# Feed-forward steps of a Mamba-2 block: activation loads, residual loads and x additions in another order

## The chip, the cores and the metric

The kernel runs on one core of a Trainium2 chip. The metric is device time in microseconds (us) of one execution, lower is better. The kernel before takes 1127.0 us (median of three runs, 1125.57 to 1128.95). A core has TensorE (PE: matrix products, its weight loads PEld), VectorE (DVE), ScalarE (ACT), GpSimd (POOL), SyncE (SP, which here only issues DMAs) and 16 DMA engines. Each engine runs its own list of instructions in order and waits on semaphores for the others; a DMA raises its semaphore when its data has landed.

## The reference

Tokens: 2048 of 512 features, all float32. First a Mamba-2 mixer with a residual, then two gated feed-forward stages:

```
h   = x + mamba2(rmsnorm(x))                      # the mixer; h is h1 in the kernel
mlp = (silu(h2 @ gate.T) * (h2 @ up.T)) @ down.T  # h2 = rmsnorm(h), 1792 hidden features
x2  = layernorm(x + h + mlp)                      # residual: h, and x added to it
ffn = (silu(x2 @ Wg.T) * (x2 @ Wu.T)) @ Wd.T      # 1376 hidden features
out = layernorm(x2 + ffn)
```

Every operand of a product is split into a high half (rounded to the matmul's type) and a low half (the rest), and three products, high by high, high by low and low by high, make one.

## The kernel before

After the mixer come four **phases** (`ph` 0 to 3): phases 0 and 1 are the first feed-forward stage for the two halves of the tokens (1024 each, 14 tiles of 128 hidden features, F = 14), phases 2 and 3 the second stage (F = 11, padded). A phase is first F **units** (`unit`), each of 42 matmuls: seven block products with combined weights (two products of blocks are saved by adding weight blocks and token blocks beforehand, in the manner of Strassen) that give gate and up of one hidden tile for all 1024 tokens. VectorE and ScalarE make silu(gate) * up of it (`prod`), and SP stores it to DRAM (`act_scratch`, L501). Then come two **sweeps** (s = 0, 1), each of F **down steps** (`down_step`, f = 0 to F - 1; step n of a phase is s * F + f) for 512 tokens: twelve matmuls (L809 to L811) that multiply the activation tile, loaded again as `araw` (L509) and split into `a_hi` (ScalarE, L1044) and `a_lo` (VectorE, L1397), by a down-weight tile split into `dn_hi` (ScalarE, L1004) and `dn_lo` (GpSimd, L1657).

Weights of units and of down steps share a ring of four slots in SBUF: a down tile can land only when the unit whose slot it takes is done, in groups "freed" 1 to 4 (`units_before`), and the next phase's unit weights only when down tiles have been used for the last time (`last_down`). A unit's weights are loaded (`load_weights`, L407 and L408), combined by GpSimd (`sums_of_weights`, L1630 to L1635), rounded by ScalarE (L992), and their low half is taken by GpSimd (`low_of_weights`, four pieces, L1651).

The next phase's tokens come in four **pairs** of 128-row tiles (`load_pair` into `xf`): in phase 1 they are first normalised (`normalize_pair`, VectorE, L1366, two instructions); TensorE transposes a pair in front of a given step of the first sweep (`pair_steps`: steps 2, 5, 8, 10 for F = 14 and 1, 3, 5, 7 for F = 11; L738); ScalarE copies it (L1017, L1025), VectorE (L1375 to L1382) and GpSimd (L1669) make sums, ScalarE rounds them (L1033) and GpSimd takes their low half (`hf_lo`, L1676). The next pair's copy at L1025 waits for that low half.

At the end of a sweep VectorE adds the residual `res` to the four accumulated banks (`add_results`, L1409) and a layer norm follows between the next instructions (statistics L1425, application L1461). In phases 0 and 1 the residual is h + x: both are loaded (`load_res`, L517 and L519) and GpSimd adds them (`double_residual`, L1745). `load_res` of sweep 1 waits until the rows of sweep 0 have been stored out of the same buffers (`store_y`, L526).

The order is written out by hand, engine by engine, as loops over phases, units and steps; `s`, `f` and `u` decide what an engine issues after what. An engine that waits holds up all that stands behind it on its list: SP in a wait for a landing, ScalarE in a wait for a down tile, VectorE in a wait for a residual.

## Time and profile before

| | |
|---|---|
| profiled execution | 1127.03 us |
| its span (first to last instruction) | 1125.0 us |
| TensorE busy | 1039.1 us (92%), 5074 matmuls |
| VectorE busy | 744.2 us (66%) |
| GpSimd busy | 653.6 us (58%) |
| ScalarE busy | 482.7 us (43%) |
| DMA | 138.83 MB, mean 123 GB/s |
| granted TensorE clock, mean | 0.978 of full speed |

Times in a profile count from the first instruction. The phases' units start at about 335, 557, 774 and 948 us. An "idle before" is the time that an engine did nothing in front of an instruction, with the instruction or DMA that ended it. A line number (L1044) is one of the kernel before; in the changed kernel the same lines have numbers 2 to 12 higher.

### The profile page before, as it was taken

What the parts mean: (1) busy time and instruction counts of PE and PEld (TensorE: products, weight loads), DVE (VectorE), ACT (ScalarE), POOL (GpSimd) and SP (SyncE); (2) the same over time, 40 slices, a digit from 0 to 9 for tenths busy, and PEclk for the clock granted to TensorE, in tenths of its full rate; (3) what the DMA queues carried; (4) which work ended last, traced back from release to release, by engine and by line L of the source; (5) the groups of instructions that cost most, each with busy time, mean ns of one, the idle gap of its engine ahead of it and who ended that gap; (6) DMA issues with size and microseconds to landing.
All of it is one profiled execution on the core that took longest, in us unless ns stands there. A gap on an engine that the chain in (4) does not pass through costs nothing. (4 is left out here: it accounts for less than half of the span.)

```text
span 1125.0 us, 15499 instructions
## 1 busy us (share of the span) xinstructions
PE 1039.1 (92%) x5074; PEld 856.2 (76%) x5074; DVE 744.2 (66%) x1401; ACT 482.7 (43%) x849; POOL 653.6 (58%) x617
## 2 busy tenths in 40 slices
PE   4899999988549999999999999999999999999995
PEld 4777877867338888878878887887888878888884
DVE  5888988888654555586366655774566685666645
ACT  4577676675523333443233334622333542333420
POOL 6443543645733777654777766648776636876500
PEclk9899999999869999999999999999999999999998
DMA  5211111121202333673523338544334734333723
GB/s 188 95 38 38 40 56 47 47 78 36 75 10 85 112 112 112 216 243 113 196 77 111 113 122 296 210 140 150 112 113 163 278 120 160 113 113 127 266 94 121
DMA packets 68038, 138.83 MB, mean 123 GB/s; under 512 B 7680, under 2 KB 14080, under 8 KB 67840
## 3 DMA queue, kind: packets, MB, share of 16 engines
q1 hardware_dynamic: 67968, 137.95, 35.7%
q8 instruction: 37, 0.61, 0.2%
q14 instruction: 33, 0.27, 0.1%
HBM read 99.12 MB, written 38.80 MB: 123 GB/s over the span
## 5 line engine op out<-in xcount | busy, mean ns | idle before, releaser
L1651 POOL TENSOR_TENSOR slot_lo<-slot_raw,slot_hi 128x448 fp32r<-128x448 f32 x200 | 229.8, 1185 | 131.0 <-ACT slot_hi L992 131.0
L746 PE MATMUL bank<-hf_hi,slot_hi 128*128 128x512 f32 x700 | 273.9, 391 | 13.5 <-DVE hf_lo L1390 10.2
L746 PE MATMUL bank<-hf_lo,slot_hi 128*128 128x512 f32 x700 | 273.0, 390 | 0.0
L746 PE MATMUL bank<-hf_hi,slot_lo 128*128 128x512 f32 x700 | 272.9, 390 | 0.0
L746 PEld LDWEIGHTS bank<-hf_hi,slot_hi 128*128 128x128 f32 x700 | 131.7, 188 | 43.1 <-issue 10.4
L809 PE MATMUL bank<-dn_hi,a_hi 128*128 128x512 f32 x400 | 158.3, 396 | 4.1 <-DVE a_lo L1397 4.1
L1397 DVE TENSOR_TENSOR a_lo<-araw,a_hi 128x512 fp32r<-128x512 f32 x100 | 105.8, 1067 | 80.0 <-ACT a_hi L1044 79.9
L811 PE MATMUL bank<-dn_hi,a_lo 128*128 128x512 f32 x400 | 156.3, 391 | 0.0
L810 PE MATMUL bank<-dn_lo,a_hi 128*128 128x512 f32 x400 | 156.2, 391 | 0.0
L746 PEld LDWEIGHTS bank<-hf_hi,slot_lo 128*128 128x128 f32 x700 | 131.8, 188 | 27.6
L746 PEld LDWEIGHTS bank<-hf_lo,slot_hi 128*128 128x128 f32 x700 | 131.8, 188 | 27.0
L1044 ACT ACTIVATE a_hi<-araw 128x512 fp32r<-128x512 f32 x100 | 62.0, 629 | 125.6 <-PE bank L811 119.8
L603 PE MATMUL bank<-hT_hi,win_hi 128*128 128x256 f32 (+1 forms) x352 | 104.9, 298 | 11.8 <-ACT zs L854 3.3
L604 PE MATMUL bank<-hT_lo,win_hi 128*128 128x256 f32 (+1 forms) x352 | 100.5, 286 | 0.0
L605 PE MATMUL bank<-hT_hi,win_lo 128*128 128x256 f32 (+1 forms) x352 | 100.5, 286 | 0.0
L1073 ACT ACTIVATE sg<-bank 128x512 f32<-128x512 f32 x50 | 30.0, 600 | 158.1 <-PE bank L746 158.1
L1075 ACT ACTIVATE bank<-bank 128x512 f32<-128x512 f32 x50 | 29.1, 582 | 155.7 <-DVE bank L1489 155.7
L809 PEld LDWEIGHTS bank<-dn_hi,a_hi 128*128 128x128 f32 x400 | 75.5, 189 | 22.1 <-DVE a_lo L1397 6.9
L992 ACT ACTIVATE slot_hi<-slot_raw 128x1792 fp32r<-128x1792 f32 x50 | 84.7, 1695 | 12.1 <-POOL slot_raw L1635 12.1
L811 PEld LDWEIGHTS bank<-dn_hi,a_lo 128*128 128x128 f32 x400 | 75.4, 188 | 16.0
L810 PEld LDWEIGHTS bank<-dn_lo,a_hi 128*128 128x128 f32 x400 | 75.6, 189 | 15.1
L1471 DVE TENSOR_TENSOR u<-bank,u 128x512 f32<-128x512 f32 x50 | 34.6, 691 | 78.7 <-ACT u L1065 73.8
(160 smaller groups left out, 1915.3 us busy)
## 6 DMA issues: line engine op xcount, KB each, us to landing
act_scratch<-prod SPq DMA_DIRECT2D x50, 512.0 KB, 2.9
araw<-act_scratch SPq DMA_DIRECT2D x100, 256.0 KB, 3.0
slot_raw<-in_w_gu SPq DMA_DIRECT2D x50, 384.0 KB, 3.8
dn_raw<-in_w_dn SPq DMA_DIRECT2D x50, 256.0 KB, 4.8
a<-in_w_gu SPq DMA_DIRECT2D x50, 128.0 KB, 3.0
xin<-in_x SPq DMA_DIRECT2D x16, 256.0 KB, 2.9
xres<-in_x SPq DMA_DIRECT2D x16, 256.0 KB, 2.6
h_scratch<-h1b SPq DMA_DIRECT2D x16, 256.0 KB, 2.4
```

Source lines behind the costliest of these rows:

```text
L603: nc.tensor.matmul(psum, ah, bh, start=start and i == 0, stop=False)
L604: nc.tensor.matmul(psum, ah, bl, start=False, stop=False)
L605: mm = nc.tensor.matmul(psum, al, bh, start=False, stop=stop and i == n - 1)
L746: mm = nc.tensor.matmul(psum[:], w[slot][:, wb, k, :], h[:, xb, k, :], start=start and k == 0 and i == 0, stop=k == 1 and i == 2, skip_gro ...
L809: nc.tensor.matmul(psum[:], a_hi[a][:, tok], dn_hi[p][:], start=f == 0, stop=False)
L810: nc.tensor.matmul(psum[:], a_hi[a][:, tok], dn_lo[p][:], start=False, stop=False)
L811: mm = nc.tensor.matmul(psum[:], a_lo[a][:, tok], dn_hi[p][:], start=False, stop=f == F - 1)
L992: nc.scalar.activation(slot_hi[slot][:], slot_raw[slot][:].rearrange("p b (k m) -> p b k m", k=2), ACT.Copy).then_inc(wt_hi, 1)
L1044: nc.scalar.activation(a_hi[m % STEP_BUFS][:], araw[m % RAW_BUFS][:], ACT.Copy).then_inc(ahi_ready, 1)
L1397: V.tensor_tensor(a_lo[m % STEP_BUFS][:], araw[m % RAW_BUFS][:], a_hi[m % STEP_BUFS][:].bitcast(F32), ALU.subtract).then_inc(alo_ready, 1)
L1471: V.tensor_tensor(u2[i][:], b2[:], u2[i][:], ALU.add).then_inc(u2_ready, 1)
L1651: G.tensor_tensor(lo[:, part], w[:, part], hi[:, part].bitcast(F32), ALU.subtract).then_inc(wt_lo, 1)
```

## The change

It only reorders; no instruction is added or taken away.

- SP: the activation loads of steps 4 and 5 move from the first down steps into the last unit, in front of its store and of the last down tiles (freed 4). The residual loads of sweep 0 are spread over steps 4 to 7. In sweep 1 the stores of the first result and the loads of the second residual come in two halves, at steps 8 and 9, where they all came at step 9. Phase 0 loads the first two pairs of the next phase two units earlier (F - 4).
- ScalarE: the high half of step 2's activation moves into the last unit, in front of its Silu; the high halves of the down tiles freed by the last unit but one move into step 0 (their place in the list is the same but for that activation).
- VectorE: in phase 0, pair 0 is normalised in the last unit but one, and pair 1 one step earlier.
- GpSimd: the low halves of the next phase's second unit move from step 1 to step F - 2 of sweep 1, behind the addition of x to the residual, which stays at step F - 3.

```diff
--- before.py
+++ after.py
@@ -554,11 +554,14 @@
                     if f >= F - 3:
                         sp.wait_ge(gate1_full, g)
                         load_downs(ph, f - (F - 4))
+                    if f == F - 1:
+                        for n in range(2):
+                            load_act(ph, 0, RAW_BUFS + n)
                     store_act(g)
                     if ph and f == F - 2:
                         for c in range(CPF):
                             store_y(ph - 1, 1, c)
-                    if f == F - 2 and ph < NPH - 1:
+                    if f == (F - 2 if ph else F - 4) and ph < NPH - 1:
                         load_pair(ph + 1, 0)
                         load_pair(ph + 1, 1)
                     if f == F - 3:
@@ -570,19 +573,18 @@
                         if s == 0 and f == 0:
                             sp.wait_ge(gate1_full, U0[ph] + F)
                             load_downs(ph, 4)
-                        if s == 0 and f == 4:
-                            for c in range(CPF):
-                                load_res(ph, 0, c)
-                        if n + RAW_BUFS < 2 * F:
+                        if s == 0 and 4 <= f < 4 + CPF:
+                            load_res(ph, 0, f - 4)
+                        if 2 <= n < 2 * F - RAW_BUFS:
                             load_act(ph, (n + RAW_BUFS) // F, (n + RAW_BUFS) % F)
                         if s == 0 and ph < NPH - 1:
                             for j in range(2):
                                 if f == pair_steps(ph)[j] + 2:
                                     load_pair(ph + 1, j + 2)
-                        if s == 1 and f == 9:
-                            for c in range(CPF):
+                        if s == 1 and 8 <= f < 10:
+                            for c in (2 * (f - 8), 2 * (f - 8) + 1):
                                 store_y(ph, 0, c)
-                            for c in range(CPF):
+                            for c in (2 * (f - 8), 2 * (f - 8) + 1):
                                 load_res(ph, 1, c)
                         if s == 1 and ph < NPH - 1:
                             for v in range(SLOTS):
@@ -1066,7 +1068,7 @@
                 if ph == 0 and u < 2:
                     y_or_square(u)
                 if u == F - 1:
-                    for n in range(2):
+                    for n in range(3):
                         high_of_act(ph, n)
                 act.wait_ge(gate0_full, g + 1)
                 reached(act, prod0_ready, g - 1)
@@ -1075,10 +1077,14 @@
                 nc.scalar.activation(b4[:], b4[:], ACT.Silu).then_inc(silu1_done, 1)
                 if u + 2 < F and (u or ph):
                     high_of_weights(g + 2)
-                if u >= F - 3:
-                    for f in range(F):
-                        if units_before(ph, f) == u - (F - 4):
-                            high_of_down(ph, f)
+                if F - 3 <= u < F - 1:
+                    highs_of_down(ph, u - (F - 4))
+
+            def highs_of_down(ph, freed):
+
+                for f in range(FS[ph]):
+                    if units_before(ph, f) == freed:
+                        high_of_down(ph, f)
 
             def y_or_square(u):
 
@@ -1090,8 +1096,10 @@
             def down_step(ph, s, f):
 
                 F, n = FS[ph], s * FS[ph] + f
-                if n + 2 < 2 * F:
+                if 0 < n < 2 * F - 2:
                     high_of_act(ph, n + 2)
+                if s == 0 and f == 0:
+                    highs_of_down(ph, 3)
                 if s == 0 and 1 <= f <= 4:
                     late = [d for d in range(F) if units_before(ph, d) == 4]
                     if f <= len(late):
@@ -1500,7 +1508,7 @@
                     low_of_act(ph, n + 2)
                 if ph < NPH - 1 and s == 0:
                     for j in range(PAIRS):
-                        if normed(ph + 1) and f == pair_steps(ph)[j] - 2:
+                        if normed(ph + 1) and j and f == pair_steps(ph)[j] - 2 - (j == 1):
                             normalize_pair(ph + 1, j)
                         if f == pair_steps(ph)[j]:
                             sums_of_pair(ph + 1, j)
@@ -1593,6 +1601,8 @@
                             add_residual(Tile(NT1 - 1), CPT - 1)
                         if root is not None and k < 2:
                             root.step()
+                        if ph == 0 and f == F - 2 and k == 0:
+                            normalize_pair(1, 0)
                     if ph == 0 and f == 3:
                         root = h1_root(NCH // 2)
                     unit(ph, f, meanwhile)
@@ -1710,10 +1720,12 @@
                     if s == 0 and f == pair_steps(ph)[j]:
                         third_sum(ph + 1, j)
                         low_of_sums(ph + 1, j)
-                for v in range(2):
-                    if s == 1 and f == 1:
-                        sums_of_weights(U0[ph] + F + v)
-                        low_of_weights(U0[ph] + F + v)
+                if s == 1 and f == 1:
+                    sums_of_weights(U0[ph] + F)
+                    low_of_weights(U0[ph] + F)
+                    sums_of_weights(U0[ph] + F + 1)
+                if s == 1 and f == F - 2:
+                    low_of_weights(U0[ph] + F + 1)
 
             def over_queries(v):
                 return v.unsqueeze(2).to_broadcast([P, H, P])
```

On VectorE, the end of phase 0's last unit but one and the last unit; `u` and `prod` are the unit's sums and product, `xf` the rows of pair 0. Before:

```order
L1477 TENSOR_TENSOR u_0_207<-bank,u_0_207 128x512
L1483 TENSOR_TENSOR bank<-bank,u_0_205 128x512
L1487 TENSOR_TENSOR prod_215<-bank,sg_209 128x512
...
L1477 TENSOR_TENSOR u_1_208<-bank,u_1_208 128x512
L1397 TENSOR_TENSOR a_lo_220<-araw_201,a_hi_217 128x512
L1397 TENSOR_TENSOR a_lo_221<-araw_202,a_hi_218 128x512
L1483 TENSOR_TENSOR bank<-bank,u_1_206 128x512
L1487 TENSOR_TENSOR prod_216<-bank,sg_210 128x512
L1489 TENSOR_TENSOR bank<-bank,u_1_206 128x512
L1493 TENSOR_TENSOR prod_216<-bank,u_1_208 128x512
L1397 TENSOR_TENSOR a_lo_222<-araw_203,a_hi_219 128x512
L1366 SCALAR_TENSOR_TENSOR xf_192<-xf_192,h_rstd,ln_row 128x512
```

and now:

```order
L1485 TENSOR_TENSOR u_0_207<-bank,u_0_207 128x512
L1374 SCALAR_TENSOR_TENSOR xf_192<-xf_192,h_rstd,ln_row 128x512
L1374 SCALAR_TENSOR_TENSOR xf_193<-xf_193,h_rstd,ln_row 128x512
L1491 TENSOR_TENSOR bank<-bank,u_0_205 128x512
L1495 TENSOR_TENSOR prod_215<-bank,sg_209 128x512
...
L1485 TENSOR_TENSOR u_1_208<-bank,u_1_208 128x512
L1405 TENSOR_TENSOR a_lo_220<-araw_201,a_hi_217 128x512
L1405 TENSOR_TENSOR a_lo_221<-araw_202,a_hi_218 128x512
...
L1501 TENSOR_TENSOR prod_216<-bank,u_1_208 128x512
L1405 TENSOR_TENSOR a_lo_222<-araw_203,a_hi_219 128x512
L1405 TENSOR_TENSOR a_lo_220<-araw_204,a_hi_217 128x512
```

The two normalisations stood behind the last unit and the low half of step 2; now they stand between the third sum and the fourth of the last unit but one.

On ScalarE, phase 2's last unit and first down steps; `sg` and `bank<-bank` are the two Silus, `hf_hi` and `x` the copies of pair 0. Before:

```order
L1065 ACTIVATE u_0_205<-bank 128x512
L1044 ACTIVATE a_hi_219<-araw_201 128x512
L1044 ACTIVATE a_hi_217<-araw_202 128x512
L1073 ACTIVATE sg_209<-bank 128x512
L1075 ACTIVATE bank<-bank 128x512
L1004 ACTIVATE dn_hi<-dn_raw 128x512 x4
L1044 ACTIVATE a_hi_218<-araw_203 128x512
L1044 ACTIVATE a_hi_219<-araw_204 128x512
L1004 ACTIVATE dn_hi<-dn_raw 128x512
L1017 ACTIVATE hf_hi<-bank 128x4x128
L1025 ACTIVATE x_196<-bank 128x512
```

and now:

```order
L1067 ACTIVATE u_0_205<-bank 128x512
L1046 ACTIVATE a_hi_219<-araw_201 128x512
L1046 ACTIVATE a_hi_217<-araw_202 128x512
L1046 ACTIVATE a_hi_218<-araw_203 128x512
L1075 ACTIVATE sg_209<-bank 128x512
L1077 ACTIVATE bank<-bank 128x512
L1006 ACTIVATE dn_hi<-dn_raw 128x512 x4
L1046 ACTIVATE a_hi_219<-araw_204 128x512
L1006 ACTIVATE dn_hi<-dn_raw 128x512
L1019 ACTIVATE hf_hi<-bank 128x4x128
L1027 ACTIVATE x_196<-bank 128x512
```

Step 2's high half (of `araw_203`) stood behind the four down tiles; now it stands in front of the Silu.

On GpSimd, the end of phase 0's second sweep; `a_0` is the block of the next phase's second unit, `res` the residual. Before:

```order
L1631 TENSOR_TENSOR slot_raw<-slot_raw,a_0_189 128x256
L1633 TENSOR_TENSOR slot_raw<-slot_raw 128x256
L1635 TENSOR_TENSOR slot_raw<-slot_raw 128x256
L1651 TENSOR_TENSOR slot_lo<-slot_raw,slot_hi 128x448 x4
L1745 TENSOR_TENSOR res_197<-res_197,xr_211 128x512
L1745 TENSOR_TENSOR res_198<-res_198,xr_212 128x512
L1745 TENSOR_TENSOR res_199<-res_199,xr_213 128x512
L1745 TENSOR_TENSOR res_200<-res_200,xr_214 128x512
```

and now:

```order
L1641 TENSOR_TENSOR slot_raw<-slot_raw,a_0_189 128x256
L1643 TENSOR_TENSOR slot_raw<-slot_raw 128x256
L1645 TENSOR_TENSOR slot_raw<-slot_raw 128x256
L1757 TENSOR_TENSOR res_197<-res_197,xr_211 128x512
L1757 TENSOR_TENSOR res_198<-res_198,xr_212 128x512
L1757 TENSOR_TENSOR res_199<-res_199,xr_213 128x512
L1757 TENSOR_TENSOR res_200<-res_200,xr_214 128x512
L1661 TENSOR_TENSOR slot_lo<-slot_raw,slot_hi 128x448 x4
```

The four additions of x stood behind the four pieces of low halves; now they stand in front.

On SP, the same stretch, from step 7 of the second sweep. Before:

```order
L509 DMA araw_203<-act_scratch 128x512
L407 DMA a_0_189<-in_w_gu 128x256
L408 DMA slot_raw<-in_w_gu 128x768
L509 DMA araw_204<-act_scratch 128x512
L526 DMA x_scratch<-res_197 128x512
L526 DMA x_scratch<-res_198 128x512
L526 DMA x_scratch<-res_199 128x512
L526 DMA x_scratch<-res_200 128x512
L517 DMA res_197<-h_scratch 128x512
L519 DMA xr_211<-in_x 128x512
...
L517 DMA res_200<-h_scratch 128x512
L519 DMA xr_214<-in_x 128x512
```

and now:

```order
L509 DMA araw_203<-act_scratch 128x512
L526 DMA x_scratch<-res_197 128x512
L526 DMA x_scratch<-res_198 128x512
L517 DMA res_197<-h_scratch 128x512
L519 DMA xr_211<-in_x 128x512
L517 DMA res_198<-h_scratch 128x512
L519 DMA xr_212<-in_x 128x512
L407 DMA a_0_189<-in_w_gu 128x256
L408 DMA slot_raw<-in_w_gu 128x768
L509 DMA araw_204<-act_scratch 128x512
L526 DMA x_scratch<-res_199 128x512
L526 DMA x_scratch<-res_200 128x512
```

The second unit's weights (`a_0`) and the last activation load (`araw_204`) stood in front of the stores; now they stand behind two stores, which the two residual rows between them must see landed.

## Rows read from the trace of the kernel before

**Rows 1.** Waits of TensorE, 330 to 1125 us: total us, times, longest us.
```profile
PE bank L809 <- DVE a_lo L1397: 4.1, 5, 1.7
PE bank L746 <- DVE u L1474: 3.3, 2, 1.7
PE bank L738 <- DVE xf L1366: 2.4, 2, 1.4
```

**Rows 2.** Timeline of TensorE, 472 to 502: start us, us, instruction, idle before.
```profile
472.65 0.39 PE L809 MATMUL bank<-dn_hi,a_hi 128*128 128x512 f32 x1
...
477.87 0.39 PE L811 MATMUL bank<-dn_hi,a_lo 128*128 128x512 f32 x1
...
491.39 0.39 PE L811 MATMUL bank<-dn_hi,a_lo 128*128 128x512 f32 x1
...
500.46 0.39 PE L811 MATMUL bank<-dn_hi,a_lo 128*128 128x512 f32 x1
```

**Rows 3.** Busy us by engine in a stretch, then clock, DMA share, GB/s.
```profile
481.50:484.90 3.40, 3.40 (x11) 2.82 (x11) 1.55 (x4) 2.12 (x4) 1.46 (x2) 0.51 0.89 304
```

**Rows 4.** Timelines of VectorE, GpSimd and ScalarE, 458 to 490.
```profile
477.83 3.42 DVE L1366 SCALAR_TENSOR_TENSOR xf<-xf,h_rstd,ln_row 128x512 f32<-128x512 f32 x2
...
487.69 1.41 DVE L1366 SCALAR_TENSOR_TENSOR xf<-xf,h_rstd,ln_row 128x512 f32<-128x512 f32 x2
...
461.95 0.70 DVE L1483 TENSOR_TENSOR bank<-bank,u 128x512 f32<-128x512 f32 x1 [0.95 <-PE bank L746]
...
461.10 3.82 POOL L1657 TENSOR_TENSOR dn_lo<-dn_raw,dn_hi 128x512 fp32r<-128x512 f32 x3
...
466.65 0.58 ACT L1065 ACTIVATE u<-bank 128x512 f32<-128x512 f32 x1
```

**Rows 5.** Timelines of ScalarE, TensorE, GpSimd and VectorE, 694 to 713.
```profile
696.68 1.93 ACT L1004 ACTIVATE dn_hi<-dn_raw 128x512 fp32r<-128x512 f32 x3 [2.09 <-DMA dn_raw<-in_w_dn]
...
700.50 0.50 PE L809 MATMUL bank<-dn_hi,a_hi 128*128 128x512 f32 x1 [1.71 <-DVE a_lo L1397]
...
708.37 2.94 POOL L1676 TENSOR_TENSOR hf_lo<-x,hf_hi 128x1280 fp32r<-128x1280 f32 x1 [2.13 <-ACT hf_hi L1033]
...
708.84 4.71 DVE L1397 TENSOR_TENSOR a_lo<-araw,a_hi 128x512 fp32r<-128x512 f32 x2 [0.67 <-ACT a_hi L1044]
```

**Rows 6.** Timelines of GpSimd, VectorE and TensorE, 540 to 570.
```profile
553.79 4.48 POOL L1651 TENSOR_TENSOR slot_lo<-slot_raw,slot_hi 128x448 fp32r<-128x448 f32 x4 [1.81 <-ACT slot_hi L992]
558.23 5.04 POOL L1745 TENSOR_TENSOR res<-res,xr 128x512 f32<-128x512 f32 x4
...
559.63 0.69 DVE L1409 TENSOR_TENSOR res<-bank,res 128x512 f32<-128x512 f32 x1 [9.07 <-POOL res L1745]
...
563.45 0.39 PE L746 MATMUL bank<-hf_hi,slot_lo 128*128 128x512 f32 x1
565.51 0.50 PE L746 MATMUL bank<-hf_hi,slot_hi 128*128 128x512 f32 x1 [1.68 <-DVE u L1474]
```

**Rows 7.** Timeline of SP, 537 to 551.
```profile
539.93 3.52 SPq L526 DMA_DIRECT2D x_scratch<-res  x4
```

**Rows 8.** DMA issues of the whole run: KB each, median us to landing.
```profile
res<-h_scratch SPq DMA_DIRECT2D x16, 256.0 KB, 5.0
...
x_scratch<-res SPq DMA_DIRECT2D x16, 256.0 KB, 3.7
```

**Rows 9.** Timelines of ScalarE and TensorE, 883 to 918.
```profile
889.51 0.63 ACT L1004 ACTIVATE dn_hi<-dn_raw 128x512 fp32r<-128x512 f32 x1 [1.71 <-DMA dn_raw<-in_w_dn]
...
897.46 0.60 ACT L1025 ACTIVATE x<-bank 128x512 f32<-128x512 f32 x1 [2.11 <-POOL hf_lo L1676]
...
917.73 0.50 PE L809 MATMUL bank<-dn_hi,a_hi 128*128 128x512 f32 x1 [0.68 <-DVE a_lo L1397]
```

**Rows 10.** Timelines of TensorE and VectorE, 1057 to 1115.
```profile
1058.76 0.50 PE L809 MATMUL bank<-dn_hi,a_hi 128*128 128x512 f32 x1 [0.46 <-DVE a_lo L1397]
...
1113.47 1.33 DVE L1409 TENSOR_TENSOR res<-bank,res 128x512 f32<-128x512 f32 x2 [0.59 <-DMA res<-x_scratch]
```

## The prediction

> **What bounds the kernel now.** I read first who TensorE waited for, over the feed-forward part alone, then the timeline at each place named there. After the mixer TensorE is nearly always at work: apart from one wait at the start of the part, which this change does not touch, it waits for 4.1 us on the low halves of activations (line 1397, five times), 3.3 us on a VectorE sum (line 1474, twice) and 2.4 us on the normalised rows that it transposes (line 1366, twice) [rows 1]. So a gain can only come from these nine places, from what they do to the clock, and from the tail; the 2100 unit matmuls and 1200 down matmuls stay as they are. Matmuls follow each other at 0.227 us: 24 of them from 472.65 to 477.87 [rows 2].
>
> **Term 1, first steps of phase 0's down sweep.** From the last matmul of step 1 at 477.87 to the last of step 4 at 491.39 there pass 13.52 us, for eight transposes and three steps; the next such group, to 500.46, takes 9.07 us [rows 2]. The difference, 4.45 us, is the two waits for pair 0's rows and what follows them: right behind, the granted clock is 0.51 (the lower level, 1.2 GHz) from 481.5 to 484.9 [rows 3]. The change normalises pair 0 in the last unit but one, so this cause goes. Two things can take part of it back.
>
> First, the two normalisations now stand in VectorE's queue in front of the sum at 461.95, where VectorE is idle for 0.95 us [rows 4]. The two took 1.41 us with GpSimd quiet at 487.69, and 3.42 us at 477.83 beside it; at the new place GpSimd runs three low halves of down weights from 461.10 [rows 4]. I take one held and one free, 2.4 us, so that chain slips by about 1.5 us. Behind it stand ScalarE's Silu, four down conversions and the copy at 466.65 [rows 4], which TensorE needs before its fifth product. The last unit's 42 matmuls end at 472.65, so it starts at 463.1 and needs the copy 24 matmuls later, at 468.6; today the copy is ready at 467.2. A slip of 1.5 us costs about 0.3 us with the sums behind the copy; with no hold it costs nothing, with both held (slip 2.5 us) 1.4 us.
>
> Second, pair 1 is normalised one step earlier, behind pair 0's sums and in front of the low half of step 5. As the sweep itself now runs earlier, the second of these rows can meet GpSimd's low halves of pair 0's sums (2.94 us a piece [rows 5]). Held by them, step 5's low half comes about 1.4 us after TensorE wants it; not held, in time. I take 1.2 us, nearer to the held row. Term 1: 4.45 - 0.3 - 1.2 = 2.95 us, between 1.0 and 4.45 us.
>
> The Trainium skill (SBUF — State Buffer, "Who interferes with whom") says that a VectorE instruction with two SBUF inputs and a GpSimd instruction that reads SBUF do not run together, and that whichever came first keeps the port for its whole length. The 3.42 and 1.41 us agree with it [rows 4], and by it both new places are exposed; the time if both are held is the first rival's.
>
> **Term 2, the edges from phase 0 to 1 and 1 to 2.** GpSimd works off the low halves of the next phase's second unit from 553.79 for 4.48 us, and only then adds x into the residual, four times from 558.23 for 5.04 us; VectorE stands still for 9.07 us in front of its first result sum, and TensorE has its next matmul at 565.51 instead of 563.68 [rows 6]. That is 1.83 us; the second edge has the same pattern, since the two idles sum to 3.3 us [rows 1]. In the change x comes in front of those low halves: the results are summed while the last down step runs, and the stall goes. What is late next is the second unit's low halves. They are needed when unit 1 starts, 12 matmuls after 563.68, at 566.4.
>
> How early x can be added hangs on the loads, whose queue is rearranged. The first store goes out at 539.93 [rows 7]. A store lands in 3.7 us and a residual row in 5.0 us (medians) [rows 8]. So: two stores, landing at 543.6; four loads at under half a microsecond each, the second unit's weights and the last activation load behind them; two stores, landing near 550; four loads issued by 552, landed at 557; one last addition of 1.26 us, 558.3; four low halves, 562.8. That leaves 3.6 us in hand. Term 2: 2 x 1.83 = 3.66 us, between 0 and 3.66.
>
> **Term 3, phase 1's first steps.** ScalarE waits 2.09 us for down weights, converts three, and only then the activation of step 2, so TensorE's step 2 starts 1.71 us late at 700.50 [rows 5]. With that conversion moved into the last unit, the cause goes. But step 6's low half, begun at 708.84, was caught by GpSimd's low halves of pair 0's sums, which end at 711.3 [rows 5], and TensorE came to it four steps and one set of transposes after 700.50, at 712.3: there is little slack behind the wait that goes. ScalarE's chain up to there comes only about 0.5 us earlier by my reckoning, since it waits for the late down weights, and these land behind two more activation loads. Term 3: 1.1 us, between 0 and 1.75.
>
> **Term 4, phase 2's first steps.** What is left of the 4.1 us of [rows 1] after 1.71 and 0.46 us is three waits here, 1.9 us. Two belong to a chain: pair j's low halves on GpSimd release pair j+1's copy on ScalarE (2.11 us idle for it at 897.46), and its last hold ends at 917.73 [rows 9]. The chain starts behind a conversion that waited for a down weight until 889.51 [rows 9]. In the change two activation loads stand in front of this weight; at about 0.6 us for each the chain starts up to 1.25 us later, and all that it gates with it. The first wait goes, but TensorE then only arrives earlier at a later release. Term 4: -1.0 us, between -1.25 and 0.
>
> **Terms 5 and 6.** In phase 3 the 0.46 us wait at 1058.76, with the restart 0.6, goes by the same move as in term 3, without a chain behind it: 0.6 us, between 0 and 0.62 [rows 10]. At the tail the third residual row lands 0.59 us after VectorE could add it [rows 10]; its load now stands behind the landing of the third store as before, but with only one load beside it instead of three. I take 0.5 us; if the stores slow down beside the first two loads it may cost 0.7.
>
> The spread loads of the first residual and the earlier loads of pair rows cost nothing: they are wanted some six steps, or a unit, later, and the down weights pushed back by them are converted a unit later too.
>
> **Sum.** 2.95 + 3.66 + 1.1 - 1.0 + 0.6 + 0.5 = 7.8 us. The profiled execution took 1127.03 us, as good as the median of 1127.0, so 1119.2 us. Its own range is 1116.0 (all upper ends, 11.0 us) to 1123 (the lower ends of the others, with term 2 nearly whole).
>
> **Rivals.**
> 1. *The port is held at both new places.* The last unit then loses 1.4 us and step 5 some 2 us: term 1 is 1.05 us and the time 1121.1 us. For it: 3.42 us beside GpSimd. Against: at the first place the first row begins as GpSimd changes over from one operation to the next. 0.13.
> 2. *Only the waits' names change in phases 1 and 2.* Term 3 is nothing and term 4 -1.25: 1120.6 us. For it: 2.11 us for GpSimd in front of a pair's copy. Against, in phase 1: a pair there has three steps, 9.07 us. 0.12.
> 3. *x is not early.* The residual rows, loaded behind a store's round trip, come so late that the results wait for them as now: term 2 is nothing, 1122.9 us; the reordering then does not do what it says. 0.10.
> 4. *Slower: the second unit's low halves are late.* Place: SP's queue at step 8 of the second sweep, which now stands for the store's landing with the second unit's weights and the last activation load behind it. From 3.6 us beyond my reckoning each microsecond costs two (two edges); from 7.5 us the gain is eaten, at 10 us the time is 1132 us. For it: 5.0 us for a residual row in a full queue. Against: the reckoning holds these medians already. 0.05.
>
> The forecast has 0.60. A measurement of this kernel can tell about 0.3% from no change, 3.4 us; only the ends of rivals 1 to 3 and part of 4 fall inside. Faster 0.86, the same 0.09, slower 0.05. The range of 8 in 10 is 1115.5 to 1122.9 us, which takes in rivals 1 to 3.
>
> **What would show it.** In the profile after: no wait on line 1366's rows in phase 0 and no lower clock behind them; the x additions in front of the second unit's low halves and no idle 9 us on VectorE at the two edges; step 2 of phases 1, 2 and 3 without a wait; the holds in phase 2 still there, the last about 1 us later counted from the sweep's start. I am wrong if GpSimd's additions wait for a load past the last down step, if phase 0's last unit waits more than 1 us for ScalarE's copy, or if a unit 1 waits for low halves.

## The result, and the profile after

The changed kernel takes 1122.72 us (median of 8 runs, 1121.49 to 1124.89) where the kernel before takes 1127.79 us: ratio of the runs 0.9961, 95% interval 0.9949 to 0.9972, so some 4.4 us faster (the two medians lie 5.1 us apart). The forecast was 1119.2 us, 7.8 us less than before. The direction is right; the size is not: two of its terms are mis-sized, one has the wrong sign and one is missing. The profiled execution has a span of 1120.4 us (1125.0 before).

The answer to [rows 1] in the changed kernel, who TensorE waited for over the same stretch (sum, times, longest; the first is the wait at the start of the feed-forward part, 10.2 us before):

```profile
PE bank L748 <- DVE hf_lo L1398: 10.1, 1, 10.1
PE bank L811 <- DVE a_lo L1405: 4.9, 5, 2.2
PE bank L740 <- DVE xf L1374: 1.0, 1, 1.0
PE bank L748 <- ACT u L1067: 0.6, 1, 0.6
PE bank L748 <- POOL slot_lo L1661: 0.2, 1, 0.2
```

Lines are 2 to 12 higher than before (L1405 was L1397, L1374 was L1366). The 3.3 us for VectorE's sum are gone, and 1.4 of the 2.4 us for the normalised rows. But the low halves of activations now cost 4.9 us instead of 4.1, and two names are new: ScalarE's copy `u`, in the middle of phase 3's first unit (948.2), and GpSimd's `slot_lo`, at the start of its third (962.6).

The list of waits does not say in which stage they lie. This table does: each entry is the time from the first matmul of a stage to the first of the next (U a phase's units, D its two sweeps; the tail is from the last matmul's start to the end), read from the matmuls' records.

| us | U0 | D0 | U1 | D1 | U2 | D2 | U3 | D3 | tail |
|---|---|---|---|---|---|---|---|---|---|
| before | 137.89 | 84.22 | 135.44 | 81.72 | 106.88 | 66.89 | 104.90 | 60.41 | 11.92 |
| after | 138.29 | 82.44 | 133.44 | 80.28 | 104.89 | 68.50 | 106.50 | 59.61 | 12.23 |
| difference | +0.40 | -1.78 | -2.00 | -1.44 | -1.99 | +1.61 | +1.60 | -0.80 | +0.31 |
| forecast | +0.3 | -3.25 | -1.83 | -1.1 | -1.83 | +1.0 | 0 | -0.6 | -0.5 |

The stretch up to U0, which the change does not touch, varies from 334.1 to 336.7 us between executions; the stages repeat mostly within 0.3 us where nothing in them is changed (D1, U3 and the tail differ by up to 0.7, D2 once by 1.2; U0 once by 1.0, as its first matmuls run at the lower clock for a varying time). So the experiments below are read by stage, and their medians only afterwards: of those that edit the changed kernel, only 8 and 10 have an interval clear of its own.

**The edge from phase 0 to 1, as forecast.** GpSimd's and VectorE's timelines there, against [rows 6] (start, length, what ran, in brackets the idle time before it and who ended it):

```profile
551.89 5.05 POOL L1757 TENSOR_TENSOR res<-res,xr 128x512 f32<-128x512 f32 x4
556.89 4.48 POOL L1661 TENSOR_TENSOR slot_lo<-slot_raw,slot_hi 128x448 fp32r<-128x448 f32 x4
...
553.30 0.69 DVE L1417 TENSOR_TENSOR res<-bank,res 128x512 f32<-128x512 f32 x1 [2.78 <-POOL res L1757]
554.55 0.69 DVE L1417 TENSOR_TENSOR res<-bank,res 128x512 f32<-128x512 f32 x1 [0.56 <-PE bank L813]
```

x (L1757) now stands in front of the second unit's low halves (L1661), and these end at 561.4, some 3 us before that unit starts. VectorE's sums follow GpSimd's additions one by one, and TensorE waits for none of them.

**Phase 0's first steps.** VectorE and GpSimd:

```profile
484.40 1.41 DVE L1374 SCALAR_TENSOR_TENSOR xf<-xf,h_rstd,ln_row 128x512 f32<-128x512 f32 x2
485.72 5.12 DVE L1405 TENSOR_TENSOR a_lo<-araw,a_hi 128x512 fp32r<-128x512 f32 x2
...
494.99 4.09 DVE L1374 SCALAR_TENSOR_TENSOR xf<-xf,h_rstd,ln_row 128x512 f32<-128x512 f32 x2
...
485.47 3.13 POOL L1686 TENSOR_TENSOR hf_lo<-x,hf_hi 128x1280 fp32r<-128x1280 f32 x1 [1.45 <-ACT hf_hi L1035]
...
495.26 3.27 POOL L1686 TENSOR_TENSOR hf_lo<-x,hf_hi 128x1280 fp32r<-128x1280 f32 x1 [2.13 <-ACT hf_hi L1035]
```

Pair 1's two rows (484.40) are free; step 5's low half (485.72) begins 0.25 us after GpSimd's low half of pair 0's sums and is held, as feared: TensorE waits 1.14 us, until 489.2. Pair 2's rows (494.99) take 4.09 us instead of 1.41, since GpSimd begins pair 1's low half at 495.26, in front of the second row: TensorE waits 1.04 us for it. That wait was in no step of the forecast.

**Phase 2's first steps.** ScalarE, against [rows 9], and TensorE behind it:

```profile
883.90 0.63 ACT L1006 ACTIVATE dn_hi<-dn_raw 128x512 fp32r<-128x512 f32 x1 [3.31 <-DMA dn_raw<-in_w_dn]
884.44 0.58 ACT L1019 ACTIVATE hf_hi<-bank 128x512 fp32r<-128x512 f32 x1
884.92 0.59 ACT L1027 ACTIVATE x<-bank 128x512 f32<-128x512 f32 x1
...
888.59 0.50 PE L811 MATMUL bank<-dn_hi,a_hi 128*128 128x512 f32 x1 [2.19 <-DVE a_lo L1405]
```

ScalarE stands 3.31 us for the last down tile, where it stood 1.71 before; counted from the sweep's first matmul the tile lands at 10.3 us, 8.6 before, and the copy (L1027) behind it starts the chain of holds 1.7 us later. TensorE waits 2.19 us for step 4's low half there.

**The edge from phase 2 to 3.** SP's issues, GpSimd's first sum of the second unit's weights, and ScalarE behind it:

```profile
933.30 1.88 SPq L526 DMA_DIRECT2D out<-res  x2
936.36 0.93 SPq L517 DMA_DIRECT2D res<-x_scratch  x2
937.38 0.38 SPq L407 DMA_DIRECT2D a<-in_w_gu  x1
937.80 0.43 SPq L408 DMA_DIRECT2D slot_raw<-in_w_gu  x1
...
943.04 0.73 POOL L1640 TENSOR_TENSOR slot_raw<-a,slot_raw 128x256 f32<-128x256 f32 x1 [3.92 <-DMA slot_raw<-in_w_gu]
...
946.00 1.70 ACT L994 ACTIVATE slot_hi<-slot_raw 128x1792 fp32r<-128x1792 f32 x1 [11.20 <-POOL slot_raw L1645]
947.61 0.58 ACT L1067 ACTIVATE u<-bank 128x512 f32<-128x512 f32 x1
```

The weights (L407, L408) are issued after the stores have landed and the first two residual rows are under way, 4.7 us before phase 3's first matmul at 942.08; before the change it was 10.7 us:

```profile
937.11 0.33 SPq L407 DMA_DIRECT2D a<-in_w_gu  x1
```

ScalarE, held by their sums, makes unit 0's copy (L1067) too late, and later unit 2's low halves are late. TensorE's two waits there, 0.56 and 0.21 us, are half of the 1.60 us in U3; the rest is that the matmuls next to a wait follow each other more slowly (at 948.24 there are 0.95 us between two starts, 0.23 elsewhere).

**The tail.** VectorE, against the 0.59 us of [rows 10]:

```profile
1106.58 1.37 DVE L1417 TENSOR_TENSOR res<-bank,res 128x512 f32<-128x512 f32 x2 [3.79 <-PE bank L813]
1108.56 0.69 DVE L1417 TENSOR_TENSOR res<-bank,res 128x512 f32<-128x512 f32 x1 [0.61 <-DMA res<-x_scratch]
1109.49 0.69 DVE L1417 TENSOR_TENSOR res<-bank,res 128x512 f32<-128x512 f32 x1 [0.23 <-DMA res<-x_scratch]
```

The third row is as late as before and the fourth is now late too, by 0.23 us.

### The profile page after: what moved, and what is told of

It reads as the page before. It is cut to its first block, busy times and chain, and to the rows that moved or that the text cites. A ratio compares the mean times of both kernels' runs of the same rounds, so it can differ in the third digit from the quotient of the medians.

```text
span 1120.4 us, 15499 instructions
## 1 busy us (share of the span) xinstructions
PE 1037.3 (93%) x5074; PEld 854.8 (76%) x5074; DVE 755.4 (67%) x1401; ACT 482.0 (43%) x849; POOL 654.8 (58%) x617
## 3 DMA queue, kind: packets, MB, share of 16 engines
q1 hardware_dynamic: 67968, 137.95, 36.5%
## 4 chain that ended last, share of the span: by engine, by line
PE 47%; DVE 4%; POOL 2%; DMA 2%; ACT 1%; issue 1%; SPq 0%; DVEq 0%; ACTq 0%
PE bank L748 29%; PE bank L811 6%; PE bank L812 6%; PE bank L813 6%; DVE a_lo L1405 1%; DMA dn_raw<-in_w_dn 1%; POOL slot_lo L1661 1%; POOL hf_lo L1686 1%; DMA out<-res 1%; DVE xf L1374 0%; DMA slot_raw<-in_w_gu 0%; DVE x L1385 0%; PE bank L740 0%; ACT hf_hi L1035 0%; DVE res L1469 0%
## 5 line engine op out<-in xcount | busy, mean ns | idle before, releaser
L1661 POOL TENSOR_TENSOR slot_lo<-slot_raw,slot_hi 128x448 fp32r<-128x448 f32 x200 | 229.9, 1184 | 122.0 <-ACT slot_hi L994 122.0
L748 PE MATMUL bank<-hf_hi,slot_hi 128*128 128x512 f32 x700 | 274.2, 392 | 10.9 <-DVE hf_lo L1398 10.1
L1405 DVE TENSOR_TENSOR a_lo<-araw,a_hi 128x512 fp32r<-128x512 f32 x100 | 108.0, 1090 | 78.8 <-ACT a_hi L1046 78.7
L1667 POOL TENSOR_TENSOR dn_lo<-dn_raw,dn_hi 128x512 fp32r<-128x512 f32 x50 | 70.7, 1441 | 28.2 <-ACT dn_hi L1006 28.1
```

Source lines behind the costliest of these rows:

```text
L748: mm = nc.tensor.matmul(psum[:], w[slot][:, wb, k, :], h[:, xb, k, :], start=start and k == 0 and i == 0, stop=k == 1 and i == 2, skip_gro ...
L1405: V.tensor_tensor(a_lo[m % STEP_BUFS][:], araw[m % RAW_BUFS][:], a_hi[m % STEP_BUFS][:].bitcast(F32), ALU.subtract).then_inc(alo_ready, 1)
L1661: G.tensor_tensor(lo[:, part], w[:, part], hi[:, part].bitcast(F32), ALU.subtract).then_inc(wt_lo, 1)
L1667: G.tensor_tensor(dn_lo[p][:], dn_raw[p][:], dn_hi[p][:].bitcast(F32), ALU.subtract).then_inc(down_lo, 1)
```

## The experiments

Every kernel was timed beside the kernel before on the same chip; ratios are to it, and stage lengths are from one profiled execution each.

| kernel | median us | ratio, 95% | what moved, by stage |
|---|---|---|---|
| changed kernel | 1122.72 | 0.9961 (0.9949 to 0.9972) | above |
| 1 weights first | 1121.98 | 0.9950 (0.9932 to 0.9967) | U3 104.92 |
| 2 stores at step 9 | 1121.64 | 0.9947 (0.9928 to 0.9966) | U1 133.49, U2 104.91, U3 104.91, tail 11.40 |
| 3 old loads in phase 2 | 1121.48 | 0.9942 (0.9924 to 0.9960) | D2 67.07, U3 106.12 |
| 4 GpSimd after rows | 1122.44 | 0.9954 (0.9937 to 0.9970) | D0 81.29 |
| 5 before, GpSimd's move | 1123.19 | 0.9959 (0.9946 to 0.9972) | U1 133.47, U2 104.91, U3 104.93 |
| 6 before, rows | 1130.43 | 1.0028 (1.0019 to 1.0037) | U0 138.38, D0 87.15 |
| 7 late tile later | 1120.61 | 0.9939 (0.9926 to 0.9951) | D2 65.27, U3 105.83 |
| 8 four edits | 1117.18 | 0.9904 (0.9891 to 0.9917) | D0 80.57, D2 65.13, U3 104.94, tail 11.75 |
| 9 one-input row | 1122.79 | 0.9961 (0.9947 to 0.9975) | D0 81.89 |
| 10 second buffer | 1116.65 | 0.9894 (0.9880 to 0.9908) | tail 11.35, D2 66.29 |
| 11 before, loads | 1126.37 | 0.9989 (0.9980 to 0.9998) | D0 83.10, D1 80.88, D2 68.59, D3 59.61 |

**1. Weights ahead of the stores at the edge 2 to 3.** In phase 2 only:

```diff
+                        if s == 1 and ph == NPH - 2:
+                            for v in range(SLOTS):
+                                if f == last_down(ph, v) + 2:
+                                    load_next(ph, v)
                         if s == 1 and 8 <= f < 10:
```

(and the old place limited to phases 0 and 1).

> The changed kernel, but in phase 2 alone the second unit's weights of phase 3 are issued ahead of the first two stores at step 8 of the second sweep, as they stood before the change. Theory Q (the queue): phase 3's units took 1.6 us more after the change because these weights stood behind a store's round trip and reached GpSimd 4 us late. Then phase 3's units go back from 106.5 to 104.9 us, the waits for the copy at 947.3 and the low half at 962.0 go, and the whole takes 1.6 us less than the changed kernel: 1118.8 us of span, near 1121.1 us. Rival R (resources): the units are slower because GpSimd or the DMA rings are busier at this edge whatever the order; then nothing changes (within 0.4 us), or the stores, now 0.8 us later, make the first results late and it gets slower.

U3 went from 106.50 to 104.92, and no wait of TensorE is left there. (The median fell by 0.7 us only, and the two intervals overlap.) GpSimd's sums and low halves of the second unit's weights:

```profile
941.61 0.74 POOL L1644 TENSOR_TENSOR slot_raw<-a,slot_raw 128x256 f32<-128x256 f32 x1
946.37 4.49 POOL L1665 TENSOR_TENSOR slot_lo<-slot_raw,slot_hi 128x448 fp32r<-128x448 f32 x4 [1.81 <-ACT slot_hi L998]
```

GpSimd no longer waits for the DMA, and its low halves begin 1.8 us after phase 3's first matmul (944.6 here) instead of 5.7. Theory Q holds: it is the place in SP's queue.

**2. Stores and residual loads at step 9 again, in all phases.**

```diff
-                        if s == 1 and 8 <= f < 10:
-                            for c in (2 * (f - 8), 2 * (f - 8) + 1):
+                        if s == 1 and f == 9:
+                            for c in range(CPF):
```

(and the same for the loads).

> The changed kernel, but in every phase all four stores of the first result and then all four loads of the second residual stand at step 9 again, as before the change; GpSimd's new order stays. Theory Q: the split is not needed at the edges 0 to 1 and 1 to 2, since before the change the last residual row had landed by 553.2, in front of the last down step's end; these edges keep their gain (units of phases 1 and 2 at 133.4 and 104.9 us), the edge 2 to 3 gives back 1.6 us and the tail 0.3 us: 1.9 us less than the changed kernel, near 1120.8 us. Rival S (the split is what brings x forward): with the loads at step 9 the additions on GpSimd wait for rows, the low halves behind them come late, and each of the two edges loses 1 to 4 us: 1122 to 1128 us.

U1 and U2 keep their gain, U3 gives its loss back, and the tail falls by 0.8 us rather than 0.3. Rival S is out: splitting the stores brought nothing at the edges where it was wanted and cost 1.6 us at the third and some in the tail.

**3. Phase 2's activation loads as before.**

```diff
-                    if f == F - 1:
+                    if f == F - 1 and ph != 2:
                         for n in range(2):
                             load_act(ph, 0, RAW_BUFS + n)
...
-                        if 2 <= n < 2 * F - RAW_BUFS:
+                        if (0 if ph == 2 else 2) <= n < 2 * F - RAW_BUFS:
```

> The changed kernel, but in phase 2 alone the activation loads of steps 4 and 5 stand in the first down steps again, behind the last down tile. Theory L (landing in issue order): phase 2's sweeps take 1.6 us more than before the change because the last down tile lands 1.7 us later behind two more activation loads, and ScalarE waits for it in front of the first pair's copy, from which a chain of holds starts. Then the tile lands some 8.6 instead of 10.3 us after the sweep's first matmul, and the sweeps go back from 68.5 to 66.9 us or a little less (step 2's early conversion stays): near 1121.1 us. Rival M: the chain is set by GpSimd's low halves of the down tiles (five, 6.8 us in sum), which start when the tiles freed by the last unit but one land; then the sweeps keep 68.5 us and the time stays at 1122.7 us.

D2 fell from 68.50 to 67.07, the landing wait of ScalarE from 3.31 to 1.72 us. Theory L holds:

```profile
884.12 0.63 ACT L1006 ACTIVATE dn_hi<-dn_raw 128x512 fp32r<-128x512 f32 x1 [1.72 <-DMA dn_raw<-in_w_dn]
```

**4. GpSimd's low halves of pair 1's sums behind pair 2's rows.** In `low_of_sums`:

```diff
+                if ph == 1 and j == 1:
+                    pool.wait_ge(xf_ready, 2 * (q + 2))
```

> The changed kernel, with one more wait: in phase 0's first sweep GpSimd takes the low halves of pair 1's sums only when VectorE has normalised the two rows of pair 2. Theory P (the port): the wait of 1.04 us for pair 2's second row comes from that row's normalisation taking 3.4 us beside GpSimd's low halves where it takes 0.7 us alone. With GpSimd held back until the rows are done both rows take about 1.4 us together, TensorE's wait at 497.8 goes, and phase 0's sweeps fall from 82.4 to 81.4 us: 1.0 us less than the changed kernel, near 1121.7 us, if GpSimd's later low halves (by some 1 us) make nobody wait. Rival D: the rows are late because VectorE's queue is full there, not because of GpSimd; then the row still ends as late and nothing changes, or pair 2's copy, which waits for GpSimd, comes later and the sweeps get slower by up to 1 us.

The rows, and GpSimd behind them:

```profile
496.11 1.41 DVE L1374 SCALAR_TENSOR_TENSOR xf<-xf,h_rstd,ln_row 128x512 f32<-128x512 f32 x2
497.43 0.69 DVE L1405 TENSOR_TENSOR a_lo<-araw,a_hi 128x512 fp32r<-128x512 f32 x1
...
497.59 3.35 POOL L1688 TENSOR_TENSOR hf_lo<-x,hf_hi 128x1280 fp32r<-128x1280 f32 x1 [3.34 <-DVE xf L1374]
```

1.41 instead of 4.09 us, the wait is gone and D0 takes 81.29 us, 1.15 less: theory P. (U0 took 1.0 us more in this execution: the granted clock rose from the lower level 5.4 us after its first matmul, 3.3 us in the changed kernel. The edit does not touch U0.)

**5. The kernel before with GpSimd's move alone.**

```diff
-                for v in range(2):
-                    if s == 1 and f == 1:
-                        sums_of_weights(U0[ph] + F + v)
-                        low_of_weights(U0[ph] + F + v)
+                if s == 1 and f == 1:
+                    sums_of_weights(U0[ph] + F)
+                    low_of_weights(U0[ph] + F)
+                    sums_of_weights(U0[ph] + F + 1)
+                if s == 1 and f == F - 2:
+                    low_of_weights(U0[ph] + F + 1)
```

> The kernel before with one edit alone: GpSimd takes the low halves of the next phase's second unit at step F - 2 of the second sweep, behind the addition of x; every load and store stays. Theory Q: this move alone carries term 2, since the residual rows had landed by 553.2 before the change too and GpSimd's addition only stood behind the low halves. Then the units of phases 1 and 2 take 133.4 and 104.9 us instead of 135.4 and 106.9, phase 3's units stay at 104.9 and no other stage moves: 4.0 us less than before, near 1123.3 us, about what the whole change gave. Rival S: the split stores and loads of the change are needed for it; then the additions wait for the last rows and the units of phases 1 and 2 give 1 us at most, so 1126 us or more.

U1 and U2 fall by 2.0 us each and no other stage moves by more than 0.21. This one edit gives what the whole change gives. VectorE's additions run in one piece as TensorE finishes, with no wait for a row:

```profile
554.41 2.76 DVE L1409 TENSOR_TENSOR res<-bank,res 128x512 f32<-128x512 f32 x4 [4.47 <-PE bank L811]
```

**6. The kernel before with the normalisation alone moved.**

```diff
+                        if ph == 0 and f == F - 2 and k == 0:
+                            normalize_pair(1, 0)
...
-                        if normed(ph + 1) and f == pair_steps(ph)[j] - 2:
+                        if normed(ph + 1) and j and f == pair_steps(ph)[j] - 2 - (j == 1):
```

(with the pair loads at F - 4 in phase 0).

> The kernel before with the normalisation alone moved: pair 0 in the last unit but one of phase 0, pair 1 one step earlier, and the pair loads two units earlier that this needs. Theory P: the two waits for pair 0's rows go with the lower clock behind them, and in their place come two shorter ones, for step 5's low half and for pair 2's second row, both behind a VectorE operation of 3.4 us beside GpSimd's low halves of sums. Then phase 0's units take 0.3 to 0.5 us more and its sweeps 1.8 us less, as in the changed kernel: net 1.3 to 1.5 us less, near 1125.9 us. Rival I: the two new waits come from the other edits (earlier conversions and activation loads in the same steps); then the sweeps lose 3 us or more and the time is 1124.5 us or less.

Neither: it is slower than before, D0 by 2.93 us. Who TensorE waited for from 470 to 560, and then ScalarE's timeline:

```profile
PE bank L809 <- DVE a_lo L1397: 3.0, 2, 2.6
PE bank L738 <- DVE xf L1366: 0.8, 1, 0.8
```

```profile
484.62 0.63 ACT L1044 ACTIVATE a_hi<-araw 128x512 fp32r<-128x512 f32 x1 [3.48 <-DMA araw<-act_scratch]
485.16 0.61 ACT L1004 ACTIVATE dn_hi<-dn_raw 128x512 fp32r<-128x512 f32 x1
485.68 0.58 ACT L1017 ACTIVATE hf_hi<-bank 128x512 fp32r<-128x512 f32 x1
```

ScalarE stands 3.48 us for an activation that lands at 484.60 behind the down tiles, and with it pair 0's copy. In the kernel before it stands for the same activation:

```profile
482.21 0.63 ACT L1044 ACTIVATE a_hi<-araw 128x512 fp32r<-128x512 f32 x1 [2.91 <-DMA araw<-act_scratch]
```

That is 9.5 us after the sweep's first matmul; in kernel 6 it is 10.9 us, since the moved rows delay the last unit's product on VectorE: SP issues its store 0.8 us later, with these loads behind it. What follows collides worse than before: step 5's low half and pair 1's rows meet GpSimd, TensorE waits 2.65 us at 491, and then its granted clock is at the lower level for about 5 us (0.50 over 493.8 to 499.0). In the kernel before TensorE stood for pair 0's rows meanwhile, so that this landing did not show among its waits.

**7. Phase 2's last down tile converted at step 6.** ScalarE, and GpSimd alike:

```diff
-                if s == 0 and 1 <= f <= 4:
+                if s == 0 and 1 <= f <= 4 and ph != 2:
...
+                if s == 0 and f == 6 and ph == 2:
+                    high_of_down(ph, F - 1)
```

> The changed kernel, but in phase 2 the last down tile, which step 10 needs, is converted by ScalarE and GpSimd at step 6 of the first sweep instead of step 1. Theory L: what costs in phase 2 is only that ScalarE stands in this conversion until the tile lands, in front of the first pair's copy. Then ScalarE's copy of the first pair comes 2.5 to 3 us earlier, TensorE's wait of 2.2 to 2.4 us for step 4's low half goes, and phase 2's sweeps fall from 68.5 to 66.2 us or less: near 1120.6 us. The two later holds of 0.6 us may stay. Rival M: the chain starts no earlier, because GpSimd's low halves of the down tiles or the transposes hold the first pair; then the sweeps stay above 68 us.

D2 is 65.27 us, 3.2 less than in the changed kernel and 1.6 less than before; of TensorE's waits from 880 to 925 one of 0.9 us is left. The tile is needed in step 10 and had stood in front of everything in step 1. (U3, which the edit does not touch, is 0.7 us shorter here and 0.4 us in kernel 3; why was not followed up.)

**8. Four edits together:** 2, 4 and 7, and GpSimd's low halves of pair 0's sums behind step 5's low half (`pool.wait_ge(alo_ready, 6)` for j == 0).

> The changed kernel with four edits: stores and residual loads at step 9 as before the change; phase 2's last down tile converted at step 6; in phase 0 GpSimd's low halves of pair 1's sums behind pair 2's two normalisations, and those of pair 0's sums behind step 5's low half on VectorE. Each of the causes found takes its own part: 1.6 and 0.8 us (phase 3's units and the tail), 1.1 us (pair 2's row), 1.1 us (step 5's low half), 2.3 us or more in phase 2's sweeps: 6.9 us less than the changed kernel, near 1115.8 us. If GpSimd, held twice in phase 0, hands the wait on to the next pair's copy, the two parts there are lost: 1118 us. If phase 2's sweeps are bound by the pairs' chain itself, another 2 us are lost: 1120 us.

From U0 to the end it takes 779.1 us against 786.2 in the changed kernel: 7.1 us less, 6.9 expected. The fourth edit brings 0.7 us of D0 (81.29 to 80.57) instead of 1.1. The waits left (the first is the one at the start of the feed-forward part):

```profile
PE bank L748 <- DVE hf_lo L1400: 10.2, 1, 10.2
PE bank L811 <- DVE a_lo L1407: 1.2, 2, 0.9
```

**9. Pair 2's rows with one input tensor.** The multiplication by the norm's row is left out for this pair.

```diff
+                    if ph == 1 and j == 2:
+                        V.tensor_scalar(xf[b][:], xf[b][:], h1_rstd[:, m:m + 1], None, ALU.mult).then_inc(xf_ready, 1)
+                        continue
```

> The changed kernel, in which pair 2's two rows for phase 1 are multiplied by their scale alone, one SBUF tensor as input instead of two; the multiplication by the norm's row is left out for this pair. Theory P (two inputs against GpSimd): the second row took 3.4 us beside GpSimd's low halves because it reads two tensors. With one it takes about 0.5 us, as the one-input scalings at line 1461 do, GpSimd at work or not; TensorE's wait for this row (1.04 us) goes and phase 0's sweeps fall from 82.4 to 81.4 us or, if step 8's low half is held in its place, less. Rival G: any VectorE instruction is held while GpSimd runs that operation; then the row still ends when GpSimd does, after some 3 us, and the wait stays.

Theory P in this form fell. The two rows (duration in ns, shortest, median, longest):

```profile
L1375 DVE TENSOR_SCALAR xf<-xf,h_rstd x2: 479/1819/3159, 494.9 to 495.3; 128x512 f32<-128x512 f32 x2
```

One alone takes 0.48 us, the other, beside GpSimd, 3.16 us, and TensorE still waits 0.47 us for it. The hold does not ask for two input tensors. Whether every VectorE operation is held, as rival G says, is not shown by this run.

**10. Edit 8, and the second residual of phases 2 and 3 in a buffer of its own.**

```diff
+                if s and not normed(ph):
...
+                    sp.dma_start(xr[c][:], source(ph)[r:r + P, :]).then_inc(xr_in[c], 16)
+                    return
```

(with the waits for the buffer, at step 6, and VectorE adding `xr`).

> The kernel with the four edits together, in which phases 2 and 3 load the second residual into the buffer that held x in phases 0 and 1, at step 6, so that no load waits for a store's landing. Theory T (the tail): the last two additions wait 0.6 and 0.2 us for rows that were loaded behind the stores of the first result; with the rows there in time the tail takes 11.0 to 11.2 us instead of 11.8, the edge of phases 2 and 3 stays at 104.9 us: 0.7 us less than the four edits, near 1116.5 us. Rival U: the additions are bound by the last matmul anyway; then the tail stays within 0.2 us.

The additions are no longer interrupted,

```profile
1103.59 2.73 DVE L1435 TENSOR_TENSOR res<-bank,xr 128x512 f32<-128x512 f32 x4 [3.79 <-PE bank L825]
```

but the tail is 0.4 us shorter than in kernel 8, not 0.7, and kernel 2 reached 11.40 us without this buffer: the fourth addition starts at 1105.63, as the last matmul ends, so that it can't come earlier. The runs of 8 and 10 overlap, and D2 is 1.2 us longer in this execution of 10: ScalarE's first down tiles of phase 2 landed about 1.1 us later in the sweep, and the edit does not touch them. Whether that is chance was not followed up.

**11. The kernel before with the loads alone** (the activation loads of steps 4 and 5, step 2's high half, the order of the down tiles' conversions).

```diff
                 if u == F - 1:
-                    for n in range(2):
+                    for n in range(3):
                         high_of_act(ph, n)
```

(and, as in the change, the two activation loads on SP and the conversions in step 0 on ScalarE).

> The kernel before with the first part of the change alone: the activation loads of steps 4 and 5 in the last unit, step 2's high half in front of its Silu, the down tiles freed by the last unit but one converted in step 0. The rows alone made phase 0's sweeps 2.9 us longer (87.15 us), since ScalarE then stood 3.5 us for step 4's activation; both parts together made them 1.8 us shorter. Theory I (the two parts need each other): alone, the loads change phase 0's sweeps little (84.2 us, within 0.5), since pair 0's rows are the later wait; phase 1's sweeps fall to 80.3, phase 2's rise to 68.5, phase 3's fall to 59.6: 0.6 us less than before in all, near 1127 us. Rival J (the loads carry the gain of phase 0): its sweeps fall by 2 us or more with the loads alone, to 82 us, and the time is 1125 us or less.

D0 fell by 1.12 us, between the two. D2 (68.59) and D3 (59.61) came as expected; D1 fell by 0.84 us to 80.88, not to 80.3. TensorE still waits for rows in phase 0, here up to 500 us:

```profile
PE bank L741 <- DVE xf L1375: 1.8, 3, 1.0
```

These are 0.15 and 1.02 us for pair 0, where it was 1.39 and 1.01 before, and 0.66 us for pair 1; another follows for pair 2:

```profile
500.94 0.33 PE L741 MATMUL bank<-ident,xf 128*128 128x128 f32 x1 [0.66 <-DVE xf L1375]
```

So once the first stall shrinks, the later pairs' rows meet GpSimd here too. But the clock does not fall behind these waits. The window that answers to [rows 3] (stretch, its length, busy times of PE, PEld, DVE, ACT and POOL, then the granted clock, the DMA share and GB/s):

```profile
482.00:485.00 3.00, 3.00 (x15) 2.45 (x14) 2.96 (x4) 0.80 (x2) 3.00 (x3) 1.00 0.41 135
```

The clock is 1.00 where it was 0.51. So of the 1.78 us that D0 lost in the change the loads alone give 1.12, and the moved rows, with the residual loads spread over steps 4 to 7 (not run by themselves), 0.66 on top; U0 pays 0.34 for the rows (138.29 against 137.95).

## Why the prediction was right or wrong

- **Term 1 (phase 0's first steps) was mis-sized: 1.4 us less instead of 2.95.** Its two deductions came as worked out: U0 +0.40 for +0.3, and step 5's held low half 1.14 us for 1.2. The step that failed is the one before them, "so this cause goes", with all 4.45 us: it asked for one follower of the stall (pair 1), not for the next. Pair 2's second row met GpSimd 10 us later and cost 1.04 us (kernel 4 takes 1.15 off). Nor did the 4.45 us belong to the moved rows: moved alone they cost 2.93 us in D0 (kernel 6), because a late activation stood behind the stall and new holds follow it; the lower clock goes with the loads alone (kernel 11). A remainder of 0.4 us of this term is not placed.
- **Term 2 (edges 0 to 1 and 1 to 2): -3.99 for -3.66.** The mechanism is shown by kernel 5. But the working with stores and loads in two halves was beside the point: the residual rows landed in time in the kernel before too (the last at 553.2, when GpSimd had just finished its sums at 552.0); only their additions stood behind the low halves. Rival 3 was no danger for that reason.
- **A term was missing: the edge from phase 2 to 3, +1.60 us.** The prediction worked out SP's queue at step 8 for phases 0 and 1 and found 3.6 us in hand; in phase 2 the same lines run with 11 steps, so that two steps instead of five lie between them and the next unit, and no x gains by it. Rival 4 named the place and the mechanism, put it at "two edges" and let it cost only beyond 3.6 us; at the third edge it cost from the start (kernels 1 and 2).
- **Term 3: -1.44 for -1.1**, and term 5: -0.80 for -0.6, above its bound of 0.62; right in mechanism (kernel 11 has D1 -0.84 and D3 -0.80 with the loads alone; the other 0.6 of D1 is not placed, and D1 varies by as much between kernels). The wait at step 2 is gone, and step 6's low half is waited for 0.25 us, where the prediction had seen little slack. Rival 2 is out for phase 1.
- **Term 4 (phase 2's first steps): +1.61 for +1.0, above its bound of 1.25.** The mechanism is the forecast one (kernel 3, and kernel 11, where the loads alone make D2 1.7 us longer); the two loads were priced at their spacing of 0.6 us each, but the tile came 1.7 us later; the 0.5 us between is not placed. The chain carries all of that on: its last hold ends 38.4 us after the sweep's first matmul instead of 36.8 [rows 9].
- **Term 6 (the tail): +0.31 instead of -0.5.** The step that failed is that fewer loads beside it bring the third row earlier. VectorE hands over the rows to store in two halves in either kernel, so the split does not start the stores earlier; and the second two, now issued right behind the first loads, take 3.1 and 3.2 us to land instead of 2.0 and 2.2. The third row lands as late as before against the last matmul, the fourth 0.3 us later. The prediction had named this slowing as a risk and taken the other side. Kernel 2 takes 0.8 us off the tail and kernel 8 0.5; over all kernels the tail takes 11.90 to 12.39 us with the split (six of them) and 11.40 to 11.92 without it (six, kernel 10 aside): some 0.4 us apart in the mean, with as much scatter within each group.
- **The rest:** the stretch in front of U0 gave 0.5 us by chance in the profiled execution. Rival 1 put term 1 at 1.05 us, near the 1.4 measured, but for another reason: at its first place one row of two was held (2.47 us for both, 2.4 forecast), and its second place, pair 1's rows, was free. The measured time is nearly that of rival 3 (1122.9 us), whose mechanism is out, as term 2 came whole: that is coincidence. The upper end of the range given with the sum, 1123 us, leaves term 6 at its gain of 0.5; with its cost of 0.7 the same sum is 1124.3 us.

The four misses make 1.57 + 1.60 + 0.61 + 0.81 = 4.6 us; the terms that came out better and the start give 1.4 back; the profiled difference is 4.6 instead of 7.8 us.

## What to carry to other kernels

A stall hides the stalls behind it on every engine: before pricing its removal, look at what the held engines themselves wait for in the trace (2.91 us on ScalarE here), and follow the new timeline past the first follower to the next meeting of the same two instructions. When an edit stands in a loop over stages of different length, work it out for the shortest stage, not for the one it was made for. A wait in an in-order queue for something that is wanted much later, such as the conversion of a tile for step 10 in step 1, is worth moving by itself: with each cause taken separately the kernel came to 0.9904 (0.9891 to 0.9917).

## What the runs showed of the hardware

- A VectorE row with one SBUF tensor as input took 3.16 us beside GpSimd's low half where it takes 0.48 us alone (kernel 9). The same section that the prediction drew on, of the Trainium skill (SBUF — State Buffer, "Who interferes with whom"), also says that `tensor_scalar` can enter a mode that uses both ports and then contends; the run agrees with that, and the expectation had used only the half of the rule on two inputs.
- Operations on 128x4 are held too. VectorE's and GpSimd's timelines in the changed kernel:

```profile
532.02 0.70 DVE L1185 TENSOR_TENSOR f_tmp<-f_tmp,f_rstd 128x4 f32<-128x4 f32 x1
532.75 0.66 DVE L1187 SCALAR_TENSOR_TENSOR f_rstd<-f_tmp,f_rstd 128x4 f32<-128x4 f32 x1
...
534.14 0.16 DVE L1185 TENSOR_TENSOR f_tmp<-f_tmp,f_rstd 128x4 f32<-128x4 f32 x1
...
531.41 1.29 POOL L1640 TENSOR_TENSOR slot_raw<-a,slot_raw 128x256 f32<-128x256 f32 x1 [11.48 <-DMA slot_raw<-in_w_gu]
532.65 0.74 POOL L1641 TENSOR_TENSOR slot_raw<-slot_raw,a 128x256 f32<-128x256 f32 x1
```

  The same operation (L1185) takes 0.70 us when it meets GpSimd's sum (L1640) and 0.16 us in a gap between two such sums; each held one ends as the sum beside it ends (532.7, 533.4).
- The clock does not answer to a wait's length alone. Behind the wait in phase 2 it stayed at full speed after 2.19 us in the changed kernel and after 2.39 us in kernel 2 (1.00 over 890.2 to 894.0), and fell to the lower level (0.50 over 892.6 to 895.0) after 2.39 us in kernel 1. The fall left no mark on D2 (68.69 against 68.73 us), and one of the two later holds, 0.64 us in kernel 2, is gone in kernel 1.
